# First weights behind x in one queue, ten products of a filled tile, high products first

### Which function is being tuned?

```python
q = (text_hidden @ Wq).reshape(B, T_text, N_HEADS, HEAD_DIM).transpose(0, 2, 1, 3)
k = (vision_tokens @ Wk).reshape(B, T_vis, N_KV_HEADS, HEAD_DIM).transpose(0, 2, 1, 3)
...
scores = jnp.einsum('bhtd,bhsd->bhts', q, k) / scale
mask = vision_mask[:, None, None, :]
scores = jnp.where(mask, scores, -jnp.inf)
attn = jax.nn.softmax(scores, axis=-1)
...
x = x + _L0_xattn_ref(_layernorm(x, axis=-1), ctx_1024, mask_BxS2_bf1, L0_xattn_Wq, L0_xattn_Wk, L0_xattn_Wv, L0_xattn_Wo)
```

### What was edited?

The load of `wqk[0]` moves from ScalarE's queue to SyncE's, between x and the context. The fourteen identity transposes at the start and the four between the folds go; in their place TensorE does ten products of a tile `busy` that VectorE fills with ones at the very start, without waiting for the identity. The identity is finished by GpSimd ahead of the other constants. TensorE turns the normalised x before both folds, and spreads the first two banks of the mask before the first qk (`project_q(0)`) and not after it. The first bank of units 0 and 1 takes its two high x high products first, then both low x high, then both high x low; the other banks of unit 0 take high x low last. VectorE takes the mask input before the fold copy, masks bank 0 of unit 0 before the last low part of the context, and no longer copies the second query `qT`; ScalarE does that ahead of the exponentials of unit 0. ScalarE takes the turned x before its fold copy.

```diff
--- before.py
+++ after.py
@@ -57,7 +57,7 @@
 HT_GROUP = (0, 1, 2, 2, 3, 3)
 EPS = 1e-5
 
-WARM_START, WARM_FOLD, WARM_OUT, WARM_SSM, WARM_TURN, WARM_MOE = 14, 4, 6, 17, 5, 10
+WARM_START, WARM_OUT, WARM_SSM, WARM_TURN, WARM_MOE = 10, 6, 17, 5, 10
 
 
 def cross_attention_ssm_moe(nc, x, live_row, ctx, ctx_t, mask, wqk, wvo, wv_t, win_t, small_by_row, small_by_head, wout_t, w1, w2, out):
@@ -79,6 +79,7 @@
 
         keep = sbuf_in(stack)
         x_sb = keep("x_sb", [P, D])
+        busy = keep("busy", [P, P])
         ident = keep("ident", [P, P])
         after = keep("after", [P, P])
         ones = keep("ones", [P, P])
@@ -215,6 +216,7 @@
         wqk_in = [sem(f"wqk_in{buf}") for buf in range(2)]
         win_in, wout_in, w1_in, w2_in, out_sent = sem("win_in"), sem("wout_in"), sem("w1_in"), sem("w2_in"), sem("out_sent")
 
+        busy_set = sem("busy_set")
         const_set, const_ok, skip_ok, wout_ok = sem("const_set"), sem("const_ok"), sem("skip_ok"), sem("wout_ok")
         ctxT_high, ctxT_low, ctx_high, ctx_low = (sem(n) for n in ("ctxT_high", "ctxT_low", "ctx_high", "ctx_low"))
         pick_ok, bias_ok, pen_ps = sem("pick_ok"), sem("bias_ok"), sem("pen_ps")
@@ -276,6 +278,7 @@
         @block.sync
         def _(sp):
             sp.dma_start(x_sb[:], x).then_inc(x_in, 16)
+            sp.dma_start(wqk_sb[:, 0], wqk[0]).then_inc(wqk_in[0], 16)
             for j in range(NB):
                 cols = slice(j * BANK, (j + 1) * BANK)
                 sp.dma_start(ctxT_raw[:, cols], ctx_t[:, cols]).then_inc(ctxT_in[j], 16)
@@ -308,14 +311,15 @@
         @block.gpsimd
         def _(pool):
             pool.memset(ident[:], 1.0).then_inc(const_set, 1)
+            pool.wait_ge(const_set, 1)
+            pool.affine_select(out=ident[:], in_=ident[:], compare_op=ALU.is_equal, fill=0.0, base=0,
+                               pattern=[[-1, P]], channel_multiplier=1).then_inc(const_ok, 1)
             pool.memset(mhalf[:], -0.5).then_inc(const_set, 1)
             pool.memset(zero[:], 0.0).then_inc(const_set, 1)
             pool.memset(minus_one[:], -1.0).then_inc(const_set, 1)
             for tri in (after, ones, low_g):
                 pool.memset(tri[:], 1.0).then_inc(const_set, 1)
             pool.wait_ge(const_set, 7)
-            pool.affine_select(out=ident[:], in_=ident[:], compare_op=ALU.is_equal, fill=0.0, base=0,
-                               pattern=[[-1, P]], channel_multiplier=1).then_inc(const_ok, 1)
 
             def inverse_root(turn, rows):
 
@@ -445,20 +449,38 @@
                 pe.wait_ge(q_ok, p)
                 nc.tensor.matmul(misc_ps[:, 0:2 * P], wqk_sb[:, p % 2, KT * 2 * P:], qT[:], start=True, stop=True).then_inc(qk_ps, 1)
 
+            def first_scores():
+                pe.wait_ge(qkhi_ok, 1)
+                pe.wait_ge(ctxT_high, 1)
+                for n in range(2):
+                    nc.tensor.matmul(score_bank(n, 0), qk_hi[:, 0, n * P:(n + 1) * P], ctxT_hi[:, 0:BANK], start=True, stop=False)
+                pe.wait_ge(qk_ok, 1)
+                for n in range(2):
+                    nc.tensor.matmul(score_bank(n, 0), qk_lo[:, 0, n * P:(n + 1) * P], ctxT_hi[:, 0:BANK], start=False, stop=False)
+                pe.wait_ge(ctxT_low, 1)
+                for n in range(2):
+                    nc.tensor.matmul(score_bank(n, 0), qk_hi[:, 0, n * P:(n + 1) * P], ctxT_lo[:, 0:BANK], start=False, stop=True).then_inc(scores, 1)
+
+            def early_scores(j):
+                js = slice(j * BANK, (j + 1) * BANK)
+                pe.wait_ge(ctxT_high, j + 1)
+                nc.tensor.matmul(sc_ps[:, j], qk_hi[:, 0, 0:P], ctxT_hi[:, js], start=True, stop=False)
+                nc.tensor.matmul(sc_ps[:, j], qk_lo[:, 0, 0:P], ctxT_hi[:, js], start=False, stop=False)
+                pe.wait_ge(ctxT_low, j + 1)
+                nc.tensor.matmul(sc_ps[:, j], qk_hi[:, 0, 0:P], ctxT_lo[:, js], start=False, stop=True).then_inc(scores, 1)
+
             def bank_scores(n, j):
                 if j == 0 and n % 2 == 0:
                     pe.wait_ge(qkhi_ok, n // 2 + 1)
-                if n == 0:
-                    pe.wait_ge(ctxT_low, j + 1)
-                if n > 0 and (n, j) != (1, 0):
+                if n > 0:
                     pe.wait_ge(masked, 4 * (n - 1) + j + 1)
                 cols, js = slice((n % 2) * P, (n % 2 + 1) * P), slice(j * BANK, (j + 1) * BANK)
                 buf = n // 2 % 2
-                nc.tensor.matmul(score_bank(n, j), qk_hi[:, buf, cols], ctxT_hi[:, js], start=True, stop=False)
-                nc.tensor.matmul(score_bank(n, j), qk_hi[:, buf, cols], ctxT_lo[:, js], start=False, stop=False)
+                nc.tensor.matmul(sc_ps[:, j], qk_hi[:, buf, cols], ctxT_hi[:, js], start=True, stop=False)
+                nc.tensor.matmul(sc_ps[:, j], qk_hi[:, buf, cols], ctxT_lo[:, js], start=False, stop=False)
                 if j == 0 and n % 2 == 0:
                     pe.wait_ge(qk_ok, n // 2 + 1)
-                nc.tensor.matmul(score_bank(n, j), qk_lo[:, buf, cols], ctxT_hi[:, js], start=False, stop=True).then_inc(scores, 1)
+                nc.tensor.matmul(sc_ps[:, j], qk_lo[:, buf, cols], ctxT_hi[:, js], start=False, stop=True).then_inc(scores, 1)
 
             def turn_probs(m, g):
 
@@ -538,10 +560,6 @@
                 for t in ts:
                     context_high(LAST, t, slice(1, 2))
                     context_low(LAST, t)
-
-            def turn_before(n, g):
-                if n > 0:
-                    turn_probs(n - 1, g)
 
             def even_slot(n):
 
@@ -564,24 +582,27 @@
                     bank_scores(3, 2)
                     sums(0, range(4, 8))
                     return
+                if n == 0:
+                    first_scores()
+                    early_scores(1)
+                    spread_mask(2)
+                    early_scores(2)
+                    spread_mask(3)
+                    early_scores(3)
+                    project_q(1)
+                    return
                 bank_scores(n, 0)
-                if n == 0:
-                    bank_scores(1, 0)
                 bank_scores(n, 1)
-                if n == 0:
-                    spread_mask(2)
-                turn_before(n, 0)
-                turn_before(n, 1)
+                turn_probs(n - 1, 0)
+                turn_probs(n - 1, 1)
                 bank_scores(n, 2)
-                if n == 0:
-                    spread_mask(3)
                 bank_scores(n, 3)
                 sums(i - 1, (0,))
-                turn_before(n, 2)
+                turn_probs(n - 1, 2)
                 if i >= 2:
                     project_v(i - 2)
                 sums(i - 1, (1, 2))
-                turn_before(n, 3)
+                turn_probs(n - 1, 3)
                 sums(i - 1, range(3, 8))
                 if i < LAST:
                     if i >= 2:
@@ -631,19 +652,20 @@
                         pe.wait_ge(qk_ok, i + 2)
                     project_out(i - 2)
 
+            pe.wait_ge(busy_set, 1)
+            for n in range(WARM_START):
+                nc.tensor.matmul(tr_ps[:, 1, 0:P], busy[:], busy[:], start=True, stop=True)
             pe.wait_ge(const_ok, 1)
-            keep_clock(tr_ps[:, 1], WARM_START)
-            fold_weights(0)
-            keep_clock(tr_ps[:, 1], WARM_FOLD)
             pe.wait_ge(xn_ok, 1)
             for k in range(KT):
                 last = nc.tensor.transpose(tr_ps[:, 0, k * P:(k + 1) * P], xn[:, k * P:(k + 1) * P], ident[:])
             last.then_inc(xnT_ps, 1)
-            fold_weights(1)
+            for h in range(2):
+                fold_weights(h)
+            for j in range(2):
+                spread_mask(j)
             pe.wait_ge(xnT_ok, 1)
             project_q(0)
-            for j in range(2):
-                spread_mask(j)
             for n in range(NU):
                 if n % 2 == 0:
                     even_slot(n)
@@ -872,7 +894,6 @@
                 nc.scalar.copy(ctxT_hi[:, js], ctxT_raw[:, js]).then_inc(ctxT_high, 1)
 
 
-            act.dma_start(wqk_sb[:, 0], wqk[0]).then_inc(wqk_in[0], 16)
             act.dma_start(mask_u8[:], mask.rearrange("(c p) -> c p", p=P)).then_inc(mask_in, 16)
             nc.scalar.preload_act_table_set("natural_log_exp_and_others")
 
@@ -880,10 +901,10 @@
                 act.wait_ge(pen_ps, j + 1)
                 nc.scalar.copy(pen[:, j * BANK:(j + 1) * BANK], pen_bank(j)).then_inc(pen_ok[j], 1)
 
+            act.wait_ge(xnT_ps, 1)
+            nc.scalar.copy(xnT[:], tr_ps[:, 0, 0:KT * P].rearrange("p (k t) -> p k t", k=KT)).then_inc(xnT_ok, 1)
             act.wait_ge(fold_ps, 1)
             nc.scalar.copy(folded(0), sc_ps[:, 0, 0:KT * P].rearrange("p (k d) -> p k d", k=KT)).then_inc(fold_ok[0], 1)
-            act.wait_ge(xnT_ps, 1)
-            nc.scalar.copy(xnT[:], tr_ps[:, 0, 0:KT * P].rearrange("p (k t) -> p k t", k=KT)).then_inc(xnT_ok, 1)
             high_ctxT(0)
             high_qk(0)
             high_ctxT(1)
@@ -893,6 +914,7 @@
```

(24 more changed lines are left out.)

### What did one profiled run look like?

How to read it: one execution, slowest core, us unless ns; L and a number is a source line. 1 busy time by engine, 2 the same in 40 slices (tenths; PEclk the granted TensorE clock), 3 DMA queues, 4 the chain that set the end, 5 groups by cost and what they waited for, 6 DMA issues and landing times.

```text
span 180.0 us, 3189 instructions; the slowest of 8 cores (177.2 to 180.0 us)
## 1 busy us (share of the span) xinstructions
PE 172.6 (96%) x1183; PEld 146.8 (82%) x1183; DVE 118.1 (66%) x386; ACT 103.1 (57%) x180; POOL 53.5 (30%) x71
## 2 busy tenths in 40 slices
PE   5999999999999999999999999999999999999972
PEld 5868888979888988888889889888889898976540
DVE  0589993695779487839684876678584554833541
ACT  2375855848474648565855667475648701854530
POOL 2103998070008201900370055007303051321100
PEclk9999999999999999999999999999999999975999
DMA  4997999704000400040004001100202960000000
GB/s 128 223 272 210 329 340 317 256 10 146 0 2 4 139 7 0 5 146 0 0 0 148 2 0 39 39 0 0 75 0 91 361 253 0 4 0 0 4 0 7
DMA packets 5523, 15.99 MB, mean 89 GB/s; under 512 B 772, under 2 KB 1796, under 8 KB 5124
## 3 DMA queue, kind: packets, MB, share of 16 engines
q1 hardware_dynamic: 5332, 15.46, 27.4%
q10 hardware_dynamic: 176, 0.33, 0.6%
HBM read 15.76 MB, written 0.03 MB: 88 GB/s over the span
## 4 chain that ended last, share of the span: by engine, by line
PE 88%; DVE 5%; DMA 2%; ACT 1%; issue 1%; POOL 1%; DVEq 0%; POOLq 0%
PE tr_ps L473 16%; PE pv_ps L486 15%; PE sc_ps L457 8%; PE sc_ps L461 8%; PE sc_ps L458 8%; PE pv_ps L492 7%; PE misc_ps L439 4%; PE sc_ps L486 2%; DMA x_sb<-in_x 2%; PE misc_ps L446 2%; PE sc_ps L529 2%; PE sc_ps L803 2%; PE sc_ps L696 2%; PE misc_ps L409 1%; PE misc_ps L408 1%; PE misc_ps L410 1%
## 5 line engine op out<-in xcount | busy, mean ns | idle before, releaser
L827 ACT CAST pt<-tr_ps 128x512 fp32r<-128x512 f32 x64 | 36.7, 588 | 43.6 <-PE tr_ps L473 43.5
L1062 DVE TENSOR_TENSOR pt<-tr_ps,pt 128x512 fp32r<-128x512 f32 x64 | 43.4, 688 | 15.5 <-ACT pt L827 15.5
L1051 DVE CUSTOM_DVE_ANT_0 probs<-sc_ps,pen 128x512 f32<-128x512 f32 x63 | 42.4, 686 | 15.9 <-issue 15.9
L486 PE MATMUL pv_ps<-pt,ctx_hi 128*128 128x512 f32 x112 | 43.8, 417 | 0.0
L473 PE MATMUL tr_ps<-ident,probs 128*128 128x128 f32 x256 | 37.4, 273 | 0.1
L473 PEld LDWEIGHTS tr_ps<-ident,probs 128*128 128x128 f32 x256 | 30.6, 141 | 6.1 <-issue 1.0
L832 ACT ACTIVATE probs<-probs,nmax 128x2048 f32<-128x2048 f32 x16 | 32.2, 2009 | 2.0 <-DVE nmax L1056 1.4
L492 PE MATMUL pv_ps<-pt,ctx_lo 128*128 128x256 f32 x112 | 31.3, 280 | 0.0
L457 PE MATMUL sc_ps<-ctxT_hi,qk_hi 128*128 128x512 f32 x63 | 28.3, 450 | 0.0
L338 POOL TENSOR_TENSOR outT_lo<-outT,outT_hi 128x256 fp32r<-128x256 f32 x7 | 5.1, 731 | 77.7 <-ACT outT_hi L840 77.7
L461 PE MATMUL sc_ps<-ctxT_hi,qk_lo 128*128 128x512 f32 x63 | 24.8, 394 | 0.0
(11 more groups left out here) (233 smaller groups left out, 235.9 us busy)
## 6 DMA issues: line engine op xcount, KB each, us to landing
w_sb<-in_w SPq DMA_DIRECT2D x1, 3072.0 KB, 12.2
w_sb<-in_w SPq DMA_DIRECT2D x1, 2992.0 KB, 20.5
wvo_sb<-in_wvo SPq DMA_DIRECT2D x8, 320.0 KB, 3.4
wqk_sb<-in_wqk SPq DMA_DIRECT2D x7, 320.0 KB, 5.8
win<-in_win_t SPq DMA_DIRECT2D x1, 1288.0 KB, 12.1
ctxT_raw<-in_ctx_t SPq DMA_DIRECT2D x4, 256.0 KB, 6.7
wout<-in_wout_t SPq DMA_DIRECT2D x1, 512.0 KB, 8.4
wqk_sb<-in_wqk ACTq DMA_DIRECT2D x1, 320.0 KB, 4.0
```

What stands on the lines that cost most here:

```text
L486: nc.tensor.matmul(pv_bank(s).rearrange("p (z h t) -> p z h t", z=2, h=2)[:, :, heads], ctx_hi[:, t], pt[s % 2][:, t].rearrange("p (z h t) ...
L827: nc.scalar.copy(pt[(m // 2) % 2][:, 4 * g:4 * g + 4, c:c + P], tr_ps[:, g % 2].rearrange("p (s t) -> p s t", s=4)).then_inc(turned_hi, 1)
L1051: nc.vector.tensor_tensor_reduce(probs[:, n % 2, js], score_bank(n, j), pen[:, js], SCALE, -3e38, ALU.add, ALU.max, mx[:, n % 2, j:j + 1]) ...
L1062: nc.vector.tensor_tensor(buf[:, t4, 2 * P + c:3 * P + c], tr_ps[:, g % 2].rearrange("p (s t) -> p s t", s=4), buf[:, t4, c:c + P].bitcast ...
```

### How long did it take before?

| what | before |
|---|---|
| time, median of 3 runs (lowest to highest) | 181.66 us (179.61 to 182.27) |
| profiled execution, its own time | 181.68 us |
| profiled execution, span of the slowest core (core 3) | 180.0 us |
| spans of all cores | 177.2 to 180.0 us |
| TensorE busy on core 3 | 172.6 us (96%) |
| VectorE, ScalarE, GpSimd busy on core 3 | 118.1, 103.1, 53.5 us |
| chain that ended last, share of TensorE | 88% |

### Did it help?

Change in run time: +0.52%.

| what | before | changed |
|---|---|---|
| time, median of 20 executions (lowest to highest) | 181.50 us (179.61 to 183.06) | 182.11 us (181.90 to 182.47) |
| ratio to before, 95% interval | 1 | 1.0052 (1.0030 to 1.0074) |
| profiled execution, time; span of its slowest core | 181.68; 180.0 us | 182.12; 180.4 us |
| TensorE busy on that core | 172.6 us | 173.4 us |

The kernel became 0.5% slower, a small loss that is clear of its interval. Not only the median moved: the fastest execution of the changed kernel is 2.3 us slower than the fastest one of before, while the slowest one is 0.6 us faster. Something that happened in most executions before now happens in all.

A forecast was written before the change was run, and what follows sets the result against it. TensorE has almost no idle time from first scores to last sums, so only an earlier start wins: x about 1 us earlier, less about 0.2 us, exponentials near 14.1; 1.0 us off 181.66 gives 180.6 us, range 178.6 to 182.2.

The forecast's parts named there:

- The clock of the slowest core is untouched: Whole run: core 3 at granted clock 0.981 needs 1.9 us more than core 1 at 1.000, and the change leaves that.
- x lands 1 us earlier: Start: x, landing at 4.61 us, no longer competes with 320 KB of first weights and lands about 1 us earlier.
- Turn, folds and qk move with it, less about 0.2 us: Start on TensorE: these follow x, less 0.2 us for both folds behind the turn; first scores 0.8 to 1.1 us earlier.
- The sum: The prediction's total for the earlier start: 1.0 us off a run of 181.66 us.
- Exponentials of unit 0 near 14.1 us: After first scores: early bank 0 mask (0.69 us) and qT copy (0.42 us) off VectorE bring them from 15.16 to 14.1.
- the next limit: Before unit 0's exponentials: last part of the context, behind the same bytes, its high copy starting at 11.11 us.
- The other side: idle behind the ten products leaves the clock low, 182.3 us: Start: products end near 3.3 us, some 2 us idle; if clock stays low, first scores take up to 2 us more.

### Why was the prediction wrong?

**The main cause.** The forecast was 180.6 us, a gain of 1.0 us from an earlier start; the kernel lost 0.6 us. The gain is missing because the 0.9 us won on x were spent before the first scores (9.28 us before, 9.35 after): cores that keep their clock take 177.85 us before and 177.87 after, so the rewritten start is worth nothing to them. The loss is there because TensorE's clock falls to half in the tail, near 160 us, on more cores, and, by the estimate below, on cores that are later anyway: 23% of the cores at a mean of 180.28 us instead of 12% at 179.79 us, and in 20 of 20 executions instead of 34 of 40. When the sixteen instructions of 32 columns that begin about 3.5 us ahead of the fall were made to stream 128 columns in both kernels, no core of 152 fell, and the medians were 180.09 us for the kernel before and 180.10 us for the changed one.

**"The clock of the slowest core is untouched": the step that failed for the loss.** The prediction saw that core 3 of the profiled execution, at a clock of 0.981, needed 1.9 us more than core 1, and took it for something that the change would leave alone. It was the metric: the slowest of eight cores was one that fell in 33 of 40 executions. The change left the cost of a fall as it was: from the first product of z (one of the state-space projections) to the end of the core it took 23.7 to 23.8 us on all nine traced cores that fell and 21.4 to 21.5 us on all others, 2.3 us more. The 1.9 us between cores 3 and 1 hid this, since core 1 reached that product 0.43 us later (156.61 and 156.18 us). What changed is how many cores fall and which ones. Each traced fall came 3.3 to 3.7 us behind that product. As an estimate from the 2.3 us, the cores that fell would have ended near 177.5 us in the kernel before and near 178.0 us in the changed one.

**"x lands 1 us earlier": right.** Its statistics started at 3.29 us instead of 4.22, the turn at 5.59 instead of 6.45.

**"Turn, folds and qk move with it, less about 0.2 us": the step that failed for the gain, by its size.** From turn to first scores it took 2.83 us before and 3.76 after, so that 0.93 us and not 0.2 were given back, and the scores came at 9.35 us instead of 9.28. Fold 0 and the mask spreads used to run while TensorE waited for x, and for the high copy of qk; now both stand in the chain behind the turn, and TensorE waits 0.46 us for that copy with nothing to do. The sum counted only the folds and left the spreads out, which take 0.54 us on the traced core (0.32 + 0.22). Putting fold 0 ahead of the turn and the spreads behind qk again, with eight filler products, brought two cores of eight to first scores at 8.2 us but the mean only to 9.37: the weights now land behind x, TensorE waited for them (1.20 us on one core), and on three cores the clock rose late.

**"Exponentials of unit 0 near 14.1 us": wrong.** They came at 15.54 us, 15.24 before. The prediction took the last part of the context for the next limit. The bank masked early and the copy taken off VectorE free engines that weren't the limit: TensorE's row of scores, spreads and the second query has no gap to close and begins at the first scores. With the score order, the early mask and the query copy put back as they were they came at 15.34 us, in one execution each, and cores that kept their clock took 177.88 us instead of 177.87: this part is worth nothing either.

**"The other side: idle behind the ten products leaves the clock low, 182.3 us": the number was near, the mechanism not there.** Ten fp32 products were counted like ten transposes of 0.23 us (the 0.15 us set beside them is one instruction of eight in its row too, half a product). But they are twenty instructions and hold TensorE for 4.63 us, up to the turn, and the clock rose at 4.6 to 7.3 us on the eight cores (5.0 to 7.6 before). That 182.11 us came near 182.3 is luck. The mechanism did appear in kernels that leave TensorE idle for the weights: with the queue alone changed, and with eight products and fold 0 ahead of the turn, some cores whose clock rose only at 9.2 to 10.9 us took 179.0 to 180.0 us, with no fall in the tail. The Trainium skill, TensorE: Matmul & The Clock Gate, section "What's actually happening", says that a monitor sets the clock by how busy the array has been recently; the core that sat idle for 1.20 us and whose eight instructions of qk then took 1.95 us instead of 1.16 agrees.

**What stays open.** Why the share rose from 12% to 23%, and why it now meets later cores. In the changed kernel first scores follow the moment at which the clock rose, from 8.76 us on a core where it rose at 5.2 us to 9.78 us where it rose at 7.3, half a microsecond for each (one core of eight, where x landed 0.7 us late, is off that line); so the core's clock and the core's work are coupled from the start on. That this brings more and later cores to the bad place in the tail is argued, not shown.

### What carries over to other kernels?

Where the metric is the slowest of many cores, read the granted clock of every core in every execution first, and compare the cores that kept their clock apart from those that did not: here the cores that kept it showed a difference of 0.02 us, and those that did not showed where the loss was. To price a fall, time cores from one fixed instruction to the end: whole spans said 1.9 us, this said 2.3. If one clock level explains the slowest core, mend the stretch before the fall ahead of any tuning at the start: streaming 128 columns instead of 32 in sixteen instructions took the changed kernel from 182.11 to 180.10 us, while the whole rewritten start was worth nothing. And filler isn't free once its input is early: count its instructions, not its calls, and don't move work out of a wait into the chain.

### What did the runs show of the hardware that was not expected?

- On nine of the 48 traced cores of six kernels with the narrow products the clock fell in the tail, on the one shown after TensorE had been busy 2.81 of 3.00 us (156 to 159 us), with sixteen instructions of 32 columns and then transposes; it stayed low for 6.8 us and cost 2.3 us; the same sixteen with 128 columns (1.95 us instead of 1.87) were followed by no fall in 152 cores. The Trainium skill, TensorE: Matmul & The Clock Gate, section "What's actually happening", says that the level which this activity monitor sets is either half or full and never between; the clock records of all 64 traced cores here hold only 1.0 and 0.5.
- A product of 128x128 by 128x128 in fp32 is two matmul instructions, ten being x20 in the timeline; an identity transpose of the same size is one, fourteen being x14.
- With only the first weights put behind x in one queue, x landed 1.2 us earlier and the weights 0.8 us later: fold 0 began at 5.46 us, waiting for them on six of eight cores, instead of 4.95.
- In the kernel with eight filler products and fold 0 ahead of the turn, three of eight cores, whose clock rose at 9.2 to 10.5 us instead of by 7.6 us, ended 1.4 to 2.2 us over the 177.85 us of a core that kept its clock, with a mean granted clock of 1.000, which counts from the rise on.
